# Order of the opening on ScalarE and VectorE, and a closing chain by token halves

### What does this kernel compute?

```python
x = x + ln(retention(ln(x)))       # scores = (q k^T) * D, D[i,j] = GAMMA**(i-j) for i >= j; scores @ v
x = x + ln(ffn(ln(x)))
# ffn: h = silu(x W1 s1) * (x W2 s2); h = gelu(h H1 s); h = gelu(h H2 s); h W3 s3
# hidden width 512, ln without weights, eps 1e-5, everything float32
```

### What does the change do?

In the opening, the product for the values' weights is issued ahead of the first half of `r`, on TensorE and in ScalarE's copies; ScalarE's fourth tanh of tile 0 stands ahead of the copy of tile 1's `r`; VectorE does gate and product of block 0 ahead of the scaled mean of tile 2. In the closing, TensorE does `W_3` half by half instead of block by block, transposes half 0 ahead of half 1's last block, the statistics, the root and the residual are by halves, and the mean is taken off by ScalarE instead of VectorE, with a negated mean that VectorE makes.

```diff
--- before.py
+++ after.py
@@ -163,7 +163,8 @@
         ln_stats = [sem(f"ln{i}_stats") for i in range(4)]
         ln_rstd = [sem(f"ln{i}_rstd") for i in range(4)]
         xs_bias, ln_bias = sem("ln0_bias"), sem("ln3_bias")
-        last_stats, last_rstd = sem("last_stats"), sem("last_rstd")
+        last_stats, last_rstd = [sem(f"last_stats{h}") for h in range(2)], sem("last_rstd")
+        last_shift, last_centred = sem("last_shift"), [sem(f"last_centred{h}") for h in range(2)]
         xs_done, xsT_ps, xsT_done = sem("xs_done"), sem("xsT_ps"), sem("xsT_done")
         xT_loaded, rows_out, rows_in, xT_scaled = sem("xT_loaded"), sem("rows_out"), sem("rows_in"), sem("xT_scaled")
         y_ps, y_done = sem("y_ps"), sem("y_done")
@@ -180,7 +181,7 @@
 
         hb_lo_last, hc_lo_last = sem("hb_lo_last"), sem("hc_lo_last")
         w3_ps, ffnT_done, ffn_ps, ffn_n_done, result_done = sem("w3_ps"), sem("ffnT_done"), sem("ffn_ps"), sem("ffn_n_done"), sem("result_done")
-        last_result_done = sem("last_result_done")
+        last_result_done = [sem(f"last_result_done{h}") for h in range(2)]
 
         xs_half, xsT_ps_half, xsT_half = [sem("xs_first"), xs_done], [sem("xsT_ps_first"), xsT_ps], [sem("xsT_first"), xsT_done]
         y_ps_half, y_half = [sem("y_ps_first"), y_ps], [sem("y_first"), y_done]
@@ -356,7 +357,7 @@
             store((q + 1, 0))
             for h in range(2):
                 part = slice(2 * h, 2 * h + 2)
-                sp.wait_ge(last_result_done, h + 1)
+                sp.wait_ge(last_result_done[h], 1)
                 sp.dma_start(out_tiles[TILES - 1][:, part, :], result[1][:, part, :]).then_inc(stored[1], 16)
             sp.wait_ge(stored[0], 16 * (TILES // 2))
             sp.wait_ge(stored[1], 16 * (TILES // 2 + 1))
@@ -509,8 +510,10 @@
             for m in range(K - 1):
                 ha_low(t0, m)
             steps(first_body, body, without_attention, last_body, pool.Fori)
-            pool.wait_ge(last_stats, 4)
-            nc.gpsimd.tensor_tensor(rstd[:, 3, :], var_eps[:, 3, :], neg_half[:], ALU.pow).then_inc(last_rstd, 1)
+            for h in range(2):
+                pool.wait_ge(last_stats[h], 3)
+                part = slice(2 * h, 2 * h + 2)
+                nc.gpsimd.tensor_tensor(rstd[:, 3, part], var_eps[:, 3, part], neg_half[:, part], ALU.pow).then_inc(last_rstd, 1)
 
         @block.scalar
         def _(act):
@@ -716,9 +719,9 @@
             low_summed(0)
             act.wait_ge(scales_in, 16)
             nc.scalar.mul(half_s1[:], scales[:, S_1:S_1 + K], 0.5).then_inc(half_s1_done, 1)
-            first_r(0)
             act.wait_ge(av_ps, 2)
             nc.scalar.activation(v[:], ps_h[0][:, 0:P], ACT.Copy).then_inc(av_done, 1)
+            first_r(0)
             first_r(1)
             low_summed(1)
             xsT_copied(t1)
@@ -737,8 +740,8 @@
             tanh_half(t0, 2)
             xs_normed((1, 0), (2, 3))
             silu_rounded(t0, 1)
+            tanh_half(t0, 3)
             r_copied(t1)
-            tanh_half(t0, 3)
             silu_rounded(t0, 2)
             xsT_copied((1, 0))
             silu_rounded(t0, 3)
@@ -746,6 +749,14 @@
             for h in range(2):
                 act.wait_ge(w3_ps, TILES + h)
                 nc.scalar.activation(ffnT[:, half(h)], LAST_W[h][:, half(h)], ACT.Identity, scale=scales[:, S_3:S_3 + 1]).then_inc(ffnT_done, 1)
+
+            act.wait_ge(result_done, TILES - 1)
+            for h in range(2):
+                act.wait_ge(last_shift, h + 1)
+                for c in (2 * h, 2 * h + 1):
+                    last = nc.scalar.activation(ffn_n[:, c, :], LAST_T[h][:, chunk(c)], ACT.Identity,
+                                                bias=neg_mr[:, 1, c:c + 1], scale=ones[:])
+                last.then_inc(last_centred[h], 1)
 
         @block.vector
         def _(dve):
@@ -1111,9 +1122,11 @@
             last.then_inc(x2T_lo_done, 1)
             scores_masked(t1)
             state_chain(t1)
+            dve.wait_ge(silu_s_done, 1)
+            silu_gate(t0, 0)
+            silu_times(t0, 0)
             xs_scaled_mean((1, 0))
-            dve.wait_ge(silu_s_done, 1)
-            for m in range(K):
+            for m in range(1, K):
                 silu_gate(t0, m)
                 silu_times(t0, m)
 
@@ -1125,27 +1138,28 @@
                 dve.wait_ge(ffn_ps, TILES + h)
                 for c in (2 * h, 2 * h + 1):
                     last = nc.vector.bn_stats(stats[:, 3, c, :], LAST_T[h][:, chunk(c)])
-                last.then_inc(last_stats, 1)
-            dve.wait_ge(last_stats, 2)
-            by_itself(dve, dve_turns)
-            for c in range(CHUNKS):
-                last = nc.vector.bn_aggr(mean_var[:, 3, c, :], stats[:, 3, c, :])
-            last.then_inc(last_stats, 1)
-            dve.wait_ge(last_stats, 3)
-            nc.vector.tensor_scalar(var_eps[:, 3, :], mean_var[:, 3, :, 1], eps_col[:], ones[:], add, mult).then_inc(last_stats, 1)
-
-            dve.wait_ge(result_done, TILES - 1)
-            for c in range(CHUNKS):
-                last = nc.vector.tensor_scalar(ffn_n[:, c, :], LAST_T[c // 2][:, chunk(c)], mean_var[:, 3, c, 0:1], None, sub)
-            last.then_inc(last_stats, 1)
+                last.then_inc(last_stats[h], 1)
+                dve.wait_ge(last_stats[h], 1)
+                by_itself(dve, dve_turns)
+                for c in (2 * h, 2 * h + 1):
+                    last = nc.vector.bn_aggr(mean_var[:, 3, c, :], stats[:, 3, c, :])
+                last.then_inc(last_stats[h], 1)
+                dve.wait_ge(last_stats[h], 2)
+                part = slice(2 * h, 2 * h + 2)
+                nc.vector.tensor_scalar(var_eps[:, 3, part], mean_var[:, 3, part, 1], eps_col[:], ones[:], add, mult).then_inc(last_stats[h], 1)
+                nc.vector.tensor_scalar(neg_mr[:, 1, part], mean_var[:, 3, part, 0], -1.0, None, mult).then_inc(last_shift, 1)
+
+            def last_residual(h):
+                dve.wait_ge(last_centred[h], 1)
+                dve.wait_ge(last_rstd, h + 1)
+                for c in (2 * h, 2 * h + 1):
+                    last = nc.vector.scalar_tensor_tensor(result[1][:, c, :], ffn_n[:, c, :], rstd[:, 3, c:c + 1],
+                                                          x1[1][:, c, :], mult, add)
+                last.then_inc(last_result_done[h], 1)
+
             dve.wait_ge(stored[1], (TILES // 2 - 1) * 16)
-            dve.wait_ge(last_stats, 5)
-            dve.wait_ge(last_rstd, 1)
-            for c in range(CHUNKS):
-                last = nc.vector.scalar_tensor_tensor(result[1][:, c, :], ffn_n[:, c, :], rstd[:, 3, c:c + 1],
-                                                      x1[1][:, c, :], mult, add)
-                if c % 2 == 1:
-                    last.then_inc(last_result_done, 1)
+            last_residual(0)
+            last_residual(1)
 
         @block.tensor
         def _(pe):
@@ -1390,24 +1404,30 @@
                         last.then_inc(h2_ps, 1)
 
                     pe.wait_ge(ffnT_done, count(before(tile)))
-                    for k in range(K - 1):
-                        pe.wait_ge(hc_hi_done, count(tile, K, k + 1))
-                        wait(pe, *low_done(2, tile, k))
-                        for h in range(2):
+                    def last_half(h, blocks):
+                        for k in blocks:
+                            if k < K - 1:
+                                pe.wait_ge(hc_hi_done, count(tile, K, k + 1))
+                                wait(pe, *low_done(2, tile, k))
+                            else:
+                                pe.wait_ge(hc_hi_done, count(tile, K) + h)
+                                pe.wait_ge(hc_lo_last, count(tile) + h)
                             part(LAST_W[h][:, half(h)], W_3 + k * P, hc_hi[:, k, half(h)], k == 0, False)
-                            last = part(LAST_W[h][:, half(h)], W_3 + k * P, hc_lo[:, k, half(h)], False, False)
-                    for h in range(2):
-                        k = K - 1
-                        pe.wait_ge(hc_hi_done, count(tile, K) + h)
-                        pe.wait_ge(hc_lo_last, count(tile) + h)
-                        part(LAST_W[h][:, half(h)], W_3 + k * P, hc_hi[:, k, half(h)], False, False)
-                        last = part(LAST_W[h][:, half(h)], W_3 + k * P, hc_lo[:, k, half(h)], False, True)
-                        last.then_inc(w3_ps, 1)
-                    for h in range(2):
+                            last = part(LAST_W[h][:, half(h)], W_3 + k * P, hc_lo[:, k, half(h)], False, k == K - 1)
+                        if K - 1 in blocks:
+                            last.then_inc(w3_ps, 1)
+
+                    def last_transposed(h):
                         pe.wait_ge(ffnT_done, count(tile) + h)
                         for c in (2 * h, 2 * h + 1):
                             last = nc.tensor.transpose(LAST_T[h][:, chunk(c)], ffnT[:, chunk(c)], table[:, C_IDENT:C_IDENT + P])
```

(8 more changed lines are left out.)

### What did one profiled run look like?

How to read it: one execution, slowest core, us unless ns; L and a number is a source line. 1 busy time by engine, 2 the same in 40 slices (tenths; PEclk the granted TensorE clock), 3 DMA queues, 4 the chain that set the end, 5 groups by cost and what they waited for, 6 DMA issues and landing times.

```text
span 446.1 us, 8086 instructions
## 1 busy us (share of the span) xinstructions
PE 434.5 (97%) x2272; PEld 362.5 (81%) x2272; DVE 362.4 (81%) x1074; ACT 322.4 (72%) x585; POOL 265.0 (59%) x225
## 2 busy tenths in 40 slices
PE   8899999999999999999999999999999999999993
PEld 8778878888888888888888888888888888888782
DVE  6887978899888889888888988889898887876534
ACT  3675877787777787677778777787876778767862
POOL 3655675466675656767465676746567665444652
PEclk9999999999999999999999999999999999999997
DMA  8200012111121211112131111212111120100011
GB/s 289 102 0 26 1 48 95 48 58 51 49 83 47 94 47 47 47 47 94 47 94 47 47 47 47 94 47 94 47 47 47 47 96 1 48 0 1 1 47 51
DMA packets 25447, 25.38 MB, mean 57 GB/s; under 512 B 3152, under 2 KB 19920, under 8 KB 25168
## 3 DMA queue, kind: packets, MB, share of 16 engines
q1 hardware_dynamic: 24720, 24.63, 16.6%
q10 hardware_dynamic: 704, 0.47, 0.4%
HBM read 16.92 MB, written 4.24 MB: 47 GB/s over the span
## 4 chain that ended last, share of the span: by engine, by line
PE 84%; ACT 4%; DVE 3%; issue 2%; POOL 1%; POOLq 0%; DVEq 0%; ACTq 0%
PE ps_h L1243 47%; PE ps_z L1243 18%; PE ps_att L1204 3%; PE ps_z L1173 3%; PE ps_att L1215 3%; PE ps_att L1193 3%; PE ps_att L1206 2%; PE ps_att L1183 2%; PE ps_att L1154 1%; PE ps_z L1154 1%; ACT ha_hi L572 1%; DVE gate L852 1%; DVE h_a L860 1%; DVE ha_lo L777 1%; ACT tanh_z L566 1%
## 5 line engine op out<-in xcount | busy, mean ns | idle before, releaser
L584 ACT ACTIVATE h_g<-ps_h,scales 128x512 f32<-128x512 f32 x127 | 87.4, 688 | 59.7 <-PE ps_h L1243 59.3
L1243 PE MATMUL ps_h<-ha_hi,w_hi 128*128 128x512 f32 x256 | 102.0, 398 | 0.1
L1243 PE MATMUL ps_h<-hb_hi,w_hi 128*128 128x512 f32 (+1 forms) x256 | 101.7, 398 | 0.0
L1243 PE MATMUL ps_h<-ha_lo,w_hi 128*128 128x512 f32 x256 | 100.2, 392 | 0.6 <-DVE ha_lo L777 0.5
L1243 PE MATMUL ps_h<-hb_lo,w_hi 128*128 128x512 f32 (+1 forms) x256 | 99.4, 389 | 0.0
L379 POOL TENSOR_TENSOR hc_lo<-h_g,hc_hi 128x512 fp32r<-128x512 f32 x47 | 61.4, 1305 | 48.5 <-DVE ha_lo L777 26.2
L379 POOL TENSOR_TENSOR hb_lo<-h_g,hb_hi 128x512 fp32r<-128x512 f32 x48 | 60.9, 1283 | 23.7 <-ACT hb_hi L586 16.0
L373 POOL TENSOR_TENSOR rstd<-var_eps,neg_half 128x4 f32<-128x4 f32 x45 | 45.5, 1011 | 34.9 <-DVE var_eps L774 33.1
L777 DVE TENSOR_TENSOR ha_lo<-h_a,ha_hi 128x512 fp32r<-128x512 f32 x59 | 50.9, 862 | 9.7 <-ACT ha_hi L572 9.0
L566 ACT ACTIVATE tanh_z<-ps_z,half_s 128x512 f32<-128x512 f32 x63 | 43.4, 689 | 19.5 <-PE ps_z L1243 19.5
L1243 PEld LDWEIGHTS ps_h<-ha_lo,w_hi 128*128 128x128 f32 x256 | 48.2, 188 | 11.3 <-DVE ha_lo L777 1.8
(11 more groups left out here) (188 smaller groups left out, 811.0 us busy)
## 6 DMA issues: line engine op xcount, KB each, us to landing
rows_all<-rows SPq DMA_DIRECT2D x12, 512.0 KB, 3.6
x_late<-x SPq DMA_DIRECT2D x15, 256.0 KB, 2.4
out<-result SPq DMA_DIRECT2D x15, 256.0 KB, 2.6
x_in<-in_x SPq DMA_DIRECT2D x14, 256.0 KB, 2.8
xT<-in_xT SPq DMA_DIRECT2D x12, 256.0 KB, 3.0
w_raw<-in_ffn_w SPq DMA_DIRECT2D x2, 1024.0 KB, 9.7
w_raw<-in_ffn_w SPq DMA_DIRECT2D x1, 512.0 KB, 6.5
x_third<-in_x SPq DMA_DIRECT2D x1, 256.0 KB, 6.8
```

Source lines behind the costliest of these rows:

```text
L584: nc.scalar.activation(h_g[m][:], ps_h[m % 2][:], ACT.Gelu, scale=s_m).then_inc(done, 1)
L1243: return nc.tensor.matmul(out, w, half if exact else half.bitcast(F32), start=start, stop=stop)
```

### How long did it take before?

| what | value |
|---|---|
| median of 3 runs | 448.1 us (447.83 to 448.2) |
| profiled execution, its own time | 448.12 us |
| its span in the profile | 446.1 us |
| TensorE busy, granted clock | 434.5 us (97%), 0.995 |
| VectorE, ScalarE, GpSimd busy | 362.4, 322.4, 265.0 us |
| chain that ended last | PE 84%, ACT 4%, DVE 3%, issue 2%, POOL 1% |

### What was expected?

The prediction took TensorE, busy for 97% of the span, to bound the kernel. The opening at +0.1 us and the closing at 0.45 us less gave together -0.35 us: 447.75 us against 448.1, range 447.0 to 448.5.

### What happened to the run time?

Run time stayed within half a per cent, down by 0.35%.

The changed kernel takes 446.65 us (median of 7 runs, 446.18 to 447.24) against 448.2 us of the kernel before in the same comparison (447.82 to 448.95): ratio 0.9965, 95% interval 0.9955 to 0.9975, or 1.55 us less. The sign was right, but the forecast 0.35 us less is a quarter of what came.

The account below looks back on a forecast made before the run.

Parts of the forecast that it names:

- the forecast 0.35 us less: Whole kernel: opening at +0.1 us and closing at 0.45 us less, together -0.35 us, giving 447.75 us.
- TensorE bounds the kernel and the change acts at the two ends: Whole kernel: TensorE busy for 97% of the span; the change acts at its ends, where TensorE waits on short chains.
- The values' weights ahead of the first r give 0.45 us: Opening: TensorE's 0.42 us wait for ScalarE's copy of the weights goes; what follows starts about 0.45 us earlier.
- The mean product behind gate and product of block 0 delays ScalarE, and the opening sums to +0.1 us: Opening: mean product ends near 24.85, ScalarE starts tile 2 some 0.38 us late, GpSimd's low part slips 0.4; sum +0.1 us.
- The fourth tanh, put ahead of the copy of `r`: Opening, ScalarE: the 0.58 us copy leaves the tanh's path; it starts near 28.05, against 28.16 before.
- The closing's work shortens by 0.45 us: Closing: half 1 comes about 0.4 us later, but its root and residual shorten; residual ends near 442.0 instead of 442.48.
- The last store goes with the last result: Kernel's end: the last store moves earlier by the same 0.45 us as the last residual.
- The way to slower: the late normalisation of tile 2 delays the first hidden layer by 0.8 us and the closing gives nothing: Both ends: full 0.8 us delay, closing gain eaten by added crossings between engines: 448.9 us; chance of slower 0.08.

### Why was the prediction right in sign and wrong in size?

The main cause of the 1.55 us is the landing of the last store: 3.13 us after its issue before the change, 1.86 us after it. Before, a 16 KB fetch of instructions began at 442.85, 0.02 us ahead of the first packets of the last stores, and took 1.30 us; 34 of the stores' 544 packets, the share of one of the 16 DMA engines, came only when it had ended, alone, until 445.20. Two such fetches follow the jump by which TensorE, at the end of its work, leaves one side of a branch over the code of the other. The closing by halves puts the last transposes, and with them the jump, later: 5.38 us instead of 4.69 behind the first half-width product of the last tile's second hidden layer (433.35, 433.56 before). The packets of the 256 KB store of the tile before stayed where they were (5.71 us behind it), so the first fetch now falls behind them (they end at 440.18, where it starts). The second follows at 443.46, behind nearly all packets of the last two stores, which also come earlier (441.93 to 443.52). With the closing alone changed both fetches stand there too, and the kernel took 446.98 us. This is shown in both directions. With TensorE's jump alone made later in the kernel before, by one wait, the landing fell to 1.9 us and the time by 1.1 us (ratio 0.9972, 0.9961 to 0.9983), though its last two stores were still issued 0.52 us apart; so it wasn't their spacing (1.02 us after the change). With the jump moved in the changed kernel, by a wait and two small products, so that a fetch fell between its stores, the landing rose to 2.8 us and the time by about 1.0 us, to 0.9987 of the kernel before (0.9978 to 0.9996).

Point by point:

- *TensorE bounds the kernel and the change acts at the two ends.* Right for the work: from the last low part that TensorE waits for in the opening to the half-width products of the closing the traces before and after take the same 401.71 us. But most of the gain came behind the last result, where TensorE has long been done.
- *The values' weights ahead of the first r give 0.45 us.* Mis-sized: 0.66 us by the first product of tile 0's gated layer. TensorE's wait was 0.42 us; where the rest came from stays open.
- *The mean product behind gate and product of block 0 delays ScalarE, and the opening sums to +0.1 us.* The mechanism was there: ScalarE waits 0.60 us for the mean product, and VectorE's last low part, which before waited for ScalarE's rounding, now waits for GpSimd's low part of block 2, as forecast. The size was not: the mean product ended at 24.57 and not 24.85, so that low part on GpSimd started 0.1 us later than before (29.53 against 29.43) and not 0.4. Only 0.39 us were given back, and the opening nets -0.27 us, of the other sign. The fourth tanh, put ahead of the copy of `r`, started at 27.78 where 28.05 was forecast. With the opening alone the kernel took 448.16 us against 448.18, so in the time this isn't resolved; whether an earlier result is regularly lost to a longer landing while the fetch is in the way (3.48 us in that profile) stays open.
- *The closing's work shortens by 0.45 us.* Right mechanism, half the size: 0.25 us. Measured from that first half-width product, ScalarE's copy of the second half came 0.69 us later than before (4.86 us behind it instead of 4.17), where the forecast had 0.4. ScalarE's centring of a half takes 0.81 us and the residual waits 0.40 us for it; of the 0.46 us by which the last result came earlier, 0.21 are the opening's. That it ended at 442.02, where 442.0 was forecast, is luck: the opening's gain, which the forecast didn't have, made up for what the closing lacked.
- *The last store goes with the last result.* This is the step that failed. It took the time from the last store's issue to its landing for a constant, and that time fell by 1.27 us (3.13 to 1.86). With the closing alone the kernel took 446.98 us (ratio 0.9968, 0.9955 to 0.9981), 1.2 us less, five times the 0.24 us by which its work had shortened. The trace before held the warning: two equal stores of 128 KB landed in 2.2 and 3.1 us, and the stores' traffic had a tail of 1.1 us at under 25 GB/s.
- *The way to slower: the late normalisation of tile 2 delays the first hidden layer by 0.8 us and the closing gives nothing.* Neither came.

A first attempt to take the fetch away, holding all engines at the end of their programs until the store had landed, changed nothing (448.26 us, landing 3.53 us), because for TensorE the wait stood behind the jump. As both fetches came at their usual place while ScalarE, VectorE and GpSimd were held, the ends of these three programs aren't what asks for them.

A page of the Trainium skill bears on this, "Runtime: NRT & Kernel Launch", section "Instruction fetch mechanics": instructions are refilled in 16 KiB blocks over a DMA queue of the sequencer, and a taken branch whose target isn't in the window forces a fetch of the target. The trace agrees with the branch, as fetches follow a compare-and-branch that lasts 3.9 us at the end of TensorE's work, and with the block size for these two, of 16384 bytes; other instruction packets of the same trace have 8192. TensorE's own stall cost nothing here, as its work was done; the last store paid, with a landing 1.3 us later.

Another page of the Trainium skill, "DMA: Bandwidth & Descriptors", section "Queues, rings and completion order", says that each DMA engine goes round its queues packet by packet. The trace agrees in that the 34 packets of the stores wait for the end of the whole 16384-byte packet, 1.30 us. Whether a fetch asked for while a store's packets are there waits for all of them isn't tested: after the change the first fetch starts 1.4 us after the jump instead of 0.9, at 440.18, just where the packets of the 256 KB store end.

### What carries over to other kernels?

Read the landing of the last store as a term of its own: compare it with equal stores in the same trace, and look for a tail in the DMA view in which a sixteenth of the packets comes alone (34 of 544 here). Where a fetch of instructions stands ahead of it, move the fetch: the jump at the end of an engine's branch can be made later by a wait that is off the path. And when a change at the end of a kernel gives several times what its work has shortened, suspect such a coincidence before crediting the order of the work.

### What did the runs show of the hardware that was not expected?

- Two 16 KB instruction fetches follow TensorE's jump over the other side of its branch, the first 0.9 us after the jump starts (0.88 to 0.90 in the four traces where no store's packets are moving then) and the second 2.2 us after the first ends (2.15 to 2.22 in five). With no store's packets beside it a first fetch took 0.88 to 0.98 us; a fetch with a store's packets waiting behind it took 1.19 to 1.64 us.
- The packets of a store that stood behind a fetch started late, but weren't slower as a whole: the 34 came over 1.1 us (444.14 to 445.20), and with the fetch out of the way all 544 took 1.1 us as well (443.75 to 444.87). Some of the first took 50 to 85 ns each instead of 27.
- Two stores of 128 KB issued 0.52 us apart don't disturb each other measurably: both landed in 1.9 us.
- How late the last store landed follows how long the fetch still ran after the stores' first packet: 1.28, 1.56 and 1.61 us, with landings of 3.13, 3.48 and 3.53 us. Why the same fetch took 1.30 us in one trace and 1.64 and 1.61 us in two others stays open.
- Every trace also has an instruction packet of 8192 bytes on another queue near the last stores (443.93 to 444.40 before). It isn't what held the 34 packets, as they start when the 16 KB fetch ends (444.14), while this one still runs; what it costs besides wasn't tried.
